# Query and key loads by blocks of partitions, later constants and casts, and weighted sums in pairs

### Which function is being tuned?

```python
x = x + _layernorm(_L0_attn_ref(_layernorm(x)))   # attention
x = x + _layernorm(_L0_ffn_ref(_layernorm(x)))    # ternary weights with scales
x = x + _layernorm(_L1_attn_ref(_layernorm(x)))   # autocorrelation
x = x + _layernorm(_L1_ffn_ref(_layernorm(x)))    # weights plus low-rank parts

def _L0_attn_ref(x, Wq, Wkv, Wo, bo):
    q = jnp.dot(x, Wq).reshape(b, t, H, HD).transpose(0, 2, 1, 3)
    kv = jnp.dot(x, Wkv).reshape(b, t, G, 2, HD).transpose(2, 3, 0, 1, 4)
    k, v = (kv[:, 0], kv[:, 1])          # each broadcast over REP = 4 heads
    scores = jnp.einsum('bhqd,bhkd->bhqk', q, k)
    scores = jnp.where(causal[None, None], -jnp.inf, scores)
    weights = jax.nn.softmax(scores * (1.0 / HD ** 0.5), axis=-1)
    ctx = jnp.einsum('bhqk,bhkd->bhqd', weights, v)
    return jnp.dot(ctx.transpose(0, 2, 1, 3).reshape(b, t, d), Wo) + bo
```

### What does the change do?

Six loads of 16 partitions become three of 48, 32 and 16, whose source rows are one contiguous stretch for each partition; the six pairs are reordered for this, and the columns of the query weights are reordered on the host. The load of group 1 moves to right behind that of group 0. The scales and the bias row are loaded after SyncE's part of group 0. ScalarE waits for the low-rank stores after its part of group 0 instead of before it, and GpSimd waits for them before it issues two weight casts. Weighted sums of a step stand in pairs.

```diff
-TERMS = ((0, 0), (0, 1), (1, 0), (1, 1), (0, 2), (2, 0))
+TERMS = ((0, 0), (0, 1), (0, 2), (1, 0), (1, 1), (2, 0))
+BLOCKS = ((0, 0, 3), (1, 3, 2), (2, 5, 1))
...
         def load_q(sp, g):
-            for s, (qp, _) in enumerate(TERMS):
-                src = qp_d[qp].rearrange("(g h d) t -> g d h t", g=G, h=REP)
-                sp.dma_start(qt6[HD * s:HD * (s + 1), g % RING, :, :], src[g]).then_inc(qt_loaded, 16)
+            for qp, s, n in BLOCKS:
+                src = qp_d[qp:qp + 1].rearrange("a (g d h) t -> g a d (h t)", g=G, h=REP)
+                sp.dma_start(qt6[HD * s:HD * (s + n), g % RING, :, :].rearrange("p h t -> p (h t)"),
+                             src[g].broadcast_to([n, HD, REP * T])).then_inc(qt_loaded, 16)
...
         def act_group(act, g, shape):
...
                     if (kt, h) == OUT_STEP and shape > 0:
                         take_o(act, g - 1)
+            if shape == 0:
+                all_lora_stored(act)
...
         def pe_group(pe, g, shape):
...
-                    if slot in SUM_SLOTS[kt]:
-                        i = SUM_SLOTS[kt].index(slot)
+                    for i in [i for i, at in enumerate(SUM_SLOTS[kt]) if at == slot]:
                         if kt > 0:
                             weighted(pe, g, kt - 1, i, shape)
...
-        SUM_SLOTS = ((2,), (3, 4, 6, 7), (3, 4, 6, 7), (3, 5, 7), (1, 2, 3), (2, 3), (2, 3), (2,))
+        SUM_SLOTS = ((2,), (4, 4, 7, 7), (4, 4, 7, 7), (4, 6, 6), (1, 3, 3), (2, 2), (2, 2), (2,))
...
         def _(sp):
...
                 if j == 0:
                     sp.wait_ge(pieces_stored[0], 48)
-                    for s, (_, kp) in enumerate(TERMS):
-                        sp.dma_start(kt6[HD * s:HD * (s + 1), :, :],
-                                     kp_d[kp].rearrange("(g d) t -> d g t", g=G)).then_inc(kt_loaded, 16)
+                    for _, s, n in BLOCKS:
+                        sp.dma_start(kt6[HD * s:HD * (s + n), :, :].rearrange("p g t -> p (g t)"),
+                                     kp_d[0:n].rearrange("a (d g) t -> (a d) (g t)", g=G)).then_inc(kt_loaded, 16)
                 if j == 1:
                     sp.wait_ge(pieces_stored[1], 48)
                     load_q(sp, 0)
-                    sp.wait_ge(qt_loaded, 16 * len(TERMS))
+                    sp.wait_ge(qt_loaded, 16 * len(BLOCKS))
+                    load_q(sp, 1)
             sp.wait_ge(pieces_stored[0], 48 * 3)
             sp.wait_ge(pieces_stored[1], 48 * 2)
-            sp_early(sp)
-            load_q(sp, 1)
             for hop in range(3):
                 maxima_hop(sp, 0, hop)
             sp_group(sp, 0, 0, 0, 0)
+            sp_early(sp)
             all_lora_stored(sp)
...
         def _(pool):
...
             pool_lora(pool)
+            all_lora_stored(pool)
             pool.dma_start(w16_d[1], up_t).then_inc(w0_cast[1], 16)
             pool.dma_start(w16_d[2], down_t).then_inc(w0_cast[2], 16)
             for_groups(pool, pool_group)
...
         def _(act):
...
             for k in range(len(lora_jobs) - 2, len(lora_jobs)):
                 lora_store(act, k)
-            all_lora_stored(act)
             for_groups(act, act_group)
```

More of the change, by code:

```diff
@@ L1344, in sp_group @@
                 else:
-                    sp.wait_ge(qt_loaded, 2 * 16 * len(TERMS))
+                    sp.wait_ge(qt_loaded, 2 * 16 * len(BLOCKS))
                 load_q(sp, g + 2)
@@ L1504, in scores @@
             if u == 0 and i == 0:
-                pe.wait_ge(qt_loaded, 16 * len(TERMS) * (g + 1))
+                pe.wait_ge(qt_loaded, 16 * len(BLOCKS) * (g + 1))
             n = UNITS * g + u
@@ L1732, in _ @@
             act.wait_ge(wkv_loaded, 16)
-            nc.scalar.copy(wk.rearrange("p c (g d) -> p c g d", g=G),
+            nc.scalar.copy(wk.rearrange("p c (d g) -> p c g d", g=G),
                            wkv.rearrange("p c (g two d) -> p c g two d", g=G, two=2)[:, :, :, 0, :]).then_inc(wk_ready, 1)
@@ L1808, in _ @@
                 if j == ND:
-                    pe.wait_ge(kt_loaded, 16 * len(TERMS))
+                    pe.wait_ge(kt_loaded, 16 * len(BLOCKS))
                     pe.wait_ge(strip_ready, 1)
@@ L1891 @@
     for name in _INS:
-        give(f"in_{name}_dram", _np.ascontiguousarray(inputs[name]))
+        a = inputs[name]
+        if name == "L0_attn_Wq":
+            a = a.reshape(D, G, REP, HD).transpose(0, 1, 3, 2).reshape(D, H * HD)
+        give(f"in_{name}_dram", _np.ascontiguousarray(a))
     for name, a in zip(("dft", "power", "inverse"), tables()):
```

### Where does the old version spend its time?

The page is one execution under the profiler, slowest core; times in us unless marked ns, Lnnn a source line. Parts: engine busy times, 40 slices in busy tenths (PEclk is TensorE's granted clock), DMA queues, the critical chain, the costliest instruction groups (busy, mean ns, idle before and its releaser), DMA issues.

```text
span 859.5 us, 15383 instructions
## 1 busy us (share of the span) xinstructions
PE 742.9 (86%) x5402; PEld 426.5 (50%) x5402; DVE 623.2 (72%) x1306; ACT 354.1 (41%) x683; POOL 281.2 (33%) x334
## 2 busy tenths in 40 slices
PE   0966877999999999988969998799989999899994
PEld 0722323333333333322326676576767777677773
DVE  6612687677776777797479999986978886796703
ACT  0212213565665556677104334445453443443231
POOL 4022332112122121232204555347545334234331
PEclk9978768999999999998988999799999999999998
DMA  9399789634562735444361378441384111110200
GB/s 267 67 178 260 243 189 214 137 75 113 104 129 62 156 90 96 112 133 134 94 181 36 104 120 214 106 100 68 75 158 66 37 38 26 25 50 1 50 26 24
DMA packets 141644, 93.66 MB, mean 109 GB/s; under 512 B 112072, under 2 KB 119112, under 8 KB 141368
## 3 DMA queue, kind: packets, MB, share of 16 engines
q1 hardware_dynamic: 135136, 76.09, 39.5%
q10 hardware_dynamic: 6208, 11.28, 4.3%
q0 software_dynamic: 240, 5.51, 3.0%
HBM read 48.73 MB, written 29.04 MB: 90 GB/s over the span
## 4 chain that ended last, share of the span: by engine, by line
PE 54%; DVE 13%; DMA 11%; SPq 8%; issue 5%; ACT 5%; POOL 4%; DVEq 0%; ACTq 0%; POOLq 0%
PE ps L1247 18%; PE ps L1269 8%; PE ps L1553 8%; PE ps L1517 6%; PE ps L1530 6%; DMA arena<-qp_d 5%; PE ps L1225 4%; DMA qp_d<-arena 2%; SPq L401 2%; DVE mx L1404 2%; POOL arena L1084 2%; ACT arena L1492 2%; SPq L1296 2%; POOL arena L1078 1%; DMA arena<-arena 1%
## 5 line engine op out<-in xcount | busy, mean ns | idle before, releaser
L1247 PE MATMUL ps<-arena 128*128 128x256 f16 (+1 forms) x1952 | 233.3, 276 | 5.6 <-DMA arena<-arena 5.6
L1247 PEld LDWEIGHTS ps<-arena 128*128 128x128 f16 (+1 forms) x1952 | 194.1, 100 | 47.2 <-issue 6.9
L1492 ACT ACTIVATE arena<-ps 128x1024 f32<-128x1024 f32 (+7 forms) x256 | 161.9, 651 | 111.1 <-PE ps L1530 102.0
L1404 DVE TENSOR_REDUCE mx<-ps 128x1 f32<-128x512 f32 (+1 forms) x256 | 157.7, 654 | 42.1 <-PE ps L1520 21.8
L1078 POOL TENSOR_TENSOR arena<-arena 128x256 f32<-128x256 f32 (+1 forms) x100 | 82.4, 824 | 232.2 <-ACT arena L969 229.5
L1517 PE MATMUL ps<-arena 96*128 (+4 forms) x384 | 128.8, 353 | 26.5 <-DMA arena<-qp_d 10.2
L1269 PE MATMUL ps<-arena 128*128 128x512 f16 (+2 forms) x488 | 122.6, 382 | 17.0 <-POOL arena L1084 16.7
L1530 PE MATMUL ps<-arena 99*128 (+4 forms) x384 | 124.0, 337 | 9.6 <-ACT arena L1492 9.1
L1387 POOL TENSOR_SCALAR_AFFINE_SELECT arena<-arena 128x512 f32<-128x512 f32 x64 | 42.2, 659 | 216.1 <-ACT arena L1492 216.1
L1553 PE MATMUL ps<-arena 128*32 128x256 f32 (+1 forms) x1280 | 96.8, 374 | 4.2 <-POOL arena L1387 2.5
L1517 PEld LDWEIGHTS ps<-arena 96*128 96x128 bf16 (+1 forms) x384 | 38.4, 101 | 115.2 <-issue 64.5
(11 more groups left out here) (160 smaller groups left out, 839.6 us busy)
## 6 DMA issues: line engine op xcount, KB each, us to landing
arena<-qp_d SPq DMA_DIRECT2D x48, 128.0 KB, 5.2
lora_d<-arena ACTq DMA_DIRECT2D x20, 256.0 KB, 4.0
arena<-lora_d SPq DMA_DIRECT2D x10, 512.0 KB, 5.2
w1n_d<-arena SPq DMA_DIRECT2D x10, 512.0 KB, 3.8
arena<-rec_d SPq DMA_DIRECT2D x32, 128.0 KB, 2.7
qp_d<-arena SPq DMA_DIRECT2D x12, 256.0 KB, 3.5
w1dn_d<-arena SPq DMA_DIRECT2D x4, 704.0 KB
arena<-in_L_ffn_down_w_dram SPq DMA_DIRECT2D x4, 688.0 KB, 7.3
```

The lines of the kernel that those rows point to most:

```text
L1247: last = nc.tensor.matmul(ps[0:h, b, CH * o:CH * (o + 1)], w(t[0])[:, kt, ht * P:ht * P + h], xt[:, c, t[1], kt, :], start=(kt, t) == (0, ...
L1404: nc.vector.reduce_max(to[:, h, t:t + 1], s_bank(g, u)[:, 0:w], mybir.AxisListType.X).then_inc(s_taken, 1)
L1492: nc.scalar.activation(probs[:, kt % 2, h, kt * P:T], st_bank(h).rearrange("p b n -> p (b n)")[:, kt * P:T], ACT.Exp, scale=HD ** -0.5).th ...
```

### How long did it take before?

| | |
|---|---|
| median of three runs | 854.09 us (853.47 to 858.08) |
| profiled execution, its own time | 861.27 us |
| span of that execution | 859.5 us |
| PE busy, share of the span | 742.9 us, 86% |
| DVE busy | 623.2 us, 72% |
| ACT busy | 354.1 us, 41% |
| POOL busy | 281.2 us, 33% |
| mean granted clock of TensorE, share of full speed | 0.952 |

### What was predicted before the run?

TensorE was taken to bound most of the kernel (86% busy), with waits ordering the chain where the change acts. Gains of 7 us (start), 4 us (loop query loads) and 2 us (pairs), about 13 of 854, gave 841 us, range 829 to 851.

### What happened to the run time?

Run time went up by 8.5%.

The changed kernel takes 927.9 us (median of 10 runs, 924.66 to 930.73); the kernel before, in the runs beside it, takes 856.03 us. The ratio is 1.0847, with a 95% interval of 1.0818 to 1.0876: slower by about 72 us, where about 13 us faster was forecast.

A forecast was written before the change was run, and what follows sets the result against it.

The forecast's parts named there:

- three issues in place of six save 1.3 us a group: Query loads in the loop, on the chain of every group: three issues save about 1.3 us a group, counted as 4 us.
- The 4 us: Loop query loads: TensorE idles 20.5 us in all for them, some 10 before the loop, so 4 us gained.
- The named way to slower: Larger transfers land later, paired sums hold back exponentials, 1.5 us a group each over eight groups: about 860 us; slower 0.06.
- The changed start: Before the first exponential: earlier group 1 load and ScalarE not awaiting the last stores gain 7 of a possible 11 to 12 us.
- GpSimd's new wait: At the start: GpSimd waits for the low-rank stores before casts and masks and should take some gain back; no separate size.
- The pairs: Weighted sums in the loop: one change of matmul shape falls away per pair, counted as 2 us, partly lost to bunching.

### Why was the prediction wrong?

**The main cause.** The larger two of the three query loads of a group describe their source with the copies as the outermost dimension, 3 and 2 of them, and a transfer described so is moved by few of the 16 DMA engines: the trace shows three packets of such a load under way at a time, or fewer, for 13.2 of 15.2 us, where 16 or more had been before. In the loop a query load was 15 to 16 us in flight instead of 6.3, five times on the chain that ends last. There TensorE's matmuls waited 45.7 us for query loads instead of 2.1, and the kernel went from 856.03 to 927.9 us. With the block loads alone put into the kernel before, it took 925.71 us; with the rows made the outermost dimension and all the rest of the change kept, 847.33 us and no such wait in the loop. With transfers that repeat nothing, an outermost size of 4 gave 884.36 us and four packets at a time, and one of 2 gave 943.07 us and two, so it is the size of the outermost dimension that counts.

The Trainium skill says this on the page "DMA: Bandwidth & Descriptors", section "Rules for kernel authors": an outermost dimension of size c below 16, for example a leading broadcast of c copies, confines the whole transfer to at most c engines, and one should put a dimension that is a multiple of 16 outermost. The runs agree: 11.5 us from first issue to landing with 4 outermost, 17.3 with 3 and 2, 19.0 with 2.

**The step that failed: three issues in place of six save 1.3 us a group, and the flight stays.** The saving in issue time was real, at 1.0 us a group: three issues took 1.94 us where six had taken 2.92. But the step took for granted that the same bytes in fewer and larger transfers would be as long in flight, and looked at the count of the transfers and the length of their rows, not at how each was cut up over the engines. That term was counted as 4 us gained; it cost about 10 us a group, 46 to 47 us from one load to the next where it had been 36.5 (252.73 less 216.22 us). About 9 us of that is matmuls waiting. TensorE also ran at a lower granted clock: in the whole loop its matmuls were busy 257.2 us at a mean of 0.87, where with the rows outermost they took 242.4 us at 0.98.

**The 4 us were also read from a doubled figure.** The prediction took them from 20.5 us of waiting for these loads, half of it in the loop. That row counts the long stalls twice, once for the matmuls and once for the weight loads. The matmuls alone waited 10.2 us, 8.1 of them before the loop and 2.1 in it, so there was hardly any waiting in the loop to win back.

**The named way to slower was the right effect at the wrong size.** The prediction said that the larger transfers might land later than six small ones and gave 1.5 us a group to it and as much to the pairs, 860 us in all. (That sum does not come out: twice 1.5 us over eight groups is 24 us, and 854 + 24 is 878, so 860 would keep 18 us of gain where the prediction counted 13 in all.) It named the effect and no cause for it. The later landing measured 9 to 10 us in flight. It also stood on a load that the trace of before shows on the chain again and again in the loop, so nearly all of it counted: a load that already ends the wait has no slack to lose.

**The changed start was counted as 7 us; it moved the first exponential by 4 to 5.5 us, and the time not measurably.** In the changed kernel the first exponential came at 149.5 us instead of 141.2. That was the slow loads, not the new order: with the same slow loads and the old start it came at 155.0 us. The new order paid a price of its own. Issued ahead of the later query stores on the same queue, the slow load kept a store 19.43 us in flight, where the last such store had taken 4.94, and TensorE's matmuls waited once 14.5 us for VectorE behind it. With rows outermost the first exponential came at 129.7 us with the new start and at 133.8 with the old one, in one profile each, against 141.2 before. So of the 11.5 us gained there, the larger part belongs to the quicker loads. The medians, 847.33 us with the new start and 847.22 with the old, show no difference, but each kernel's runs spread over 6 to 7 us, so that 4 us more or less cannot be told.

**GpSimd's new wait took something back, as was said.** In the changed kernel GpSimd waited 11.5 us for the low-rank stores before its casts, and TensorE once 5.1 us for GpSimd, whose first mask came right behind the casts. With quick loads GpSimd's wait on the stores was 3.4 us.

**The pairs were counted as 2 us, and the runs cannot tell.** A pair costs 1.00 us against twice 0.57, but with the loads mended single sums gave 847.71 us and pairs 847.33, within the spread. In one profile each, pairs saved TensorE 7.5 us of work in the loop and shortened it by 2.1 us; most of the saving became idle time.

**The sum without the failed step.** With the loads spread over the engines the change is worth 9 us (847.33 against 856.07, ratio 0.9897, interval 0.9815 to 0.998), not 13. Taking back the new start alone or the pairs alone left the median where it was, so most of the gain is put down to the loads; no run has the mended loads without either of the two. And it lies mostly ahead of the loop, where the first exponential came 7.4 us earlier with the old start (133.8 against 141.2 us), not in the loop, where the prediction counted 4 us for them.

### What carries over to other kernels?

When several transfers are merged into one, look at the outermost dimension of the source as the transfer carries it (no run here changed the destination's): a broadcast or another short dimension there cost far more than the saved issues, and moving it one place inwards, with the rows outermost, brought the time back where the order of the rows was free. Before merging a load that ends a wait on the chain, price its flight as well as its issue, and read the DMA share inside its flight afterwards: 0.39 where 1.10 stood says that most engines are idle. Before counting on a wait that a row shows, see whether the row adds matmuls and weight loads.

### What did the runs show of the hardware?

A slow transfer also holds what is issued behind it on the same queue: the query store behind the slow load was 19.43 us in flight, against 4.94 before, and 4.21 with the same slow loads where the stores are issued ahead of the load of group 1. Each wait for a load also cost granted clock: TensorE, busy 6.25 us of the 15 us of such a stretch, had a mean granted clock of 0.80 there, a mix of the levels 1.2 and 2.4 GHz, against 1.00 before. After one such wait, idle from 200.4 to 210.5 us, its granted clock was 0.50 (the level of 1.2 GHz) until 214.1 us and 1.00 from 216 to 222 us; the first pair of weighted sums behind the wait took 1.86 us where a later one took 1.00. Two weighted sums of 32 columns in a row, eight matmul records each, take 1.00 us together, and one alone takes 0.57 us.
